# Value products in blocks of four key tiles, and row maxima from single banks between the exponential scores

## The diff under test

- The loop over pairs becomes a loop over groups of four key tiles. The eight exponential products and eight maxima products of a group follow each other in the order `mememememememmee` (m: one maxima product, e: one exponential product), cut to what is written below; the value products of the four tiles of the group before come behind them.
- A maxima product and its reduction now take one bank of 512 scores instead of a slot of two banks; four such banks are in turn. VectorE so has 32 reductions of 512 elements in a head instead of 16 of 1,024, and the running row maxima have four columns instead of two.
- Reciprocals, minus the maximum, its transpose, its split on GpSimd, the copies of the unnormalised output and of the sums, and the sums over keys are put at other places of the order.

```diff
+CHUNKS_PER_TILE = SEQ // 512
+CHUNKS_PER_HEAD = NQ * CHUNKS_PER_TILE
+FIRST_CHUNKS = 2 * (SLOTS + AHEAD)
+def maxima_until(n):
+    return n // 2 + 1 if n < FIRST_CHUNKS else FIRST_CHUNKS // 2 + n - FIRST_CHUNKS + 1
...
-    PAIRS = NT // 2
+    GROUP = 4
+    GROUPS = NT // GROUP
+    IN_STEP = "mememememememmee"
...
-    MAX_PAIR = (NT - AHEAD) // 2 - 1
-    TURN_PAIR, NORMALISE_ADD, SPLIT_ADD = MAX_PAIR + 1, 3, 5
-    TILE_SUM_PAIR, SUM_PAIR, COPY_PAIR = 1, 2, 3
-    INVERT_AFTER, INVERT_LAST_AFTER = (3, 4), (8, 10)
+    LAST_OF_NEXT = CHUNKS_PER_HEAD - 2 * AHEAD - 1
+    TURN_AFTER, NORMALISE_ADD, SPLIT_ADD = LAST_OF_NEXT + 6, 3, 4
+    RAW_TILE, COPY_TILE = GROUP, 2 * GROUP
+    INVERT_AFTER, INVERT_LAST_AFTER = (7, 9), (10, 12)
...
     def vector(dve):
+        def next_maximum(n):
+            h, r, c = n // CHUNKS_PER_HEAD, n % CHUNKS_PER_HEAD // CHUNKS_PER_TILE, n % CHUNKS_PER_TILE
+            dve.wait_ge(a_done, maxima_until(n))
+            dve.tensor_reduce(mx[:, h % 2, r, c:c + 1], p_a[:, n % 4, :], AX.X, ALU.max).then_inc(a_used, 1)
...
+        for h in range(H - 1):
+            for i in range(CHUNKS_PER_HEAD):
+                if chunk_ahead(h, i) is not None:
+                    next_maximum(chunk_ahead(h, i))
+                if h > 1 and i in INVERT_AFTER:
+                    invert_piece(h - 2, INVERT_AFTER.index(i))
+                if i == LAST_OF_NEXT:
+                    dve.wait_ge(a_used, maxima_until(CHUNKS_PER_HEAD * (h + 2) - 1))
                     minus_maximum(dve, h + 1, nm, mx, nm_done)
+                if i == TURN_AFTER:
                     turn_minus_maximum(dve, h + 1, m_parts, m_turned, m_split, m_turn, m_row)
...
     def tensor(pe):
-            wait(pe, a_used, SLOTS * h + r - 1)
-            max_scores(pe, r, p_a[:, r % 2], qa[u], ka[u], a_done)
+            pe.wait_ge(a_used, maxima_until(n - 4))
+            pe.matmul(p_a[:, n % 4, :], qa[u][0:ROWS, r * P:(r + 1) * P], ka[u][0:ROWS, c * 512:(c + 1) * 512],
+                      start=True, stop=True).then_inc(a_done, 1)
...
-            for j in range(PAIRS):
-                for c in range(2):
-                    exp_scores(h, 2 * j, c)
-                for kt in (2 * j, 2 * j + 1):
-                    if slot_of(h, kt):
-                        next_max_scores(*slot_of(h, kt))
...
-                for c in range(2):
-                    exp_scores(h, 2 * j + 1, c)
...
-                if PAIRS * h + j > 0:
-                    values_of_pair(PAIRS * h + j - 1)
-                if j == TILE_SUM_PAIR and h > 0:
-                    sum_tiles(h - 1)
-                if j == SUM_PAIR and h > 0:
-                    sums_added_up(h - 1)
+            for step in range(GROUPS):
+                halves, places = iter(range(2 * GROUP * step, 2 * GROUP * (step + 1))), 0
+                for kind in IN_STEP:
+                    if kind == "e":
+                        exp_scores(h, *divmod(next(halves), 2))
+                        continue
+                    if h < H - 1 and chunk_ahead(h, PLACES * step + places) is not None:
+                        next_max_scores(chunk_ahead(h, PLACES * step + places))
...
+                    places += 1
...
+                if step == 1 and h > 0:
+                    pe.wait_ge(o_raw_done, h)
+                    sums_added_up(h - 1)
+                if step == 2 and h > 0:
+                    pe.wait_ge(den_copied, h)
+                if GROUPS * h + step > 0:
+                    values_of_group(GROUPS * h + step - 1)
+                if step == 0 and h > 0:
+                    sum_tiles(h - 1)
```

More of the change, by code:

```diff
@@ L219, in maximum @@
 def maximum(dve, h, r, scores, mx, used):
-    dve.tensor_reduce(mx[:, h % 2, r // 2, r % 2:r % 2 + 1], scores, AX.XY, ALU.max).then_inc(used, 1)
+    dve.tensor_reduce(mx[:, h % 2, r // 2, 2 * (r % 2):2 * (r % 2) + 2], scores, AX.X, ALU.max).then_inc(used, 1)
 STAT1, SCALE1, QUANT, XQT, SCALED, STAT2, Y, YT, LO = 1, 2, 2, 3, 4, 5, 6, 6, 7
@@ L736, in attention @@
     o_out = T("o_out", [P, QC], F32)
-    p_a, p_b = banks[:, 0:4, :].rearrange("p (b c) q -> p b c q", b=2), banks[:, 4:4 + E_BANKS, :]
+    p_a, p_b = banks[:, 0:4, :], banks[:, 4:4 + E_BANKS, :]
     p_o, p_d = banks[:, 7, 0:QC], banks[:, 7, QC:2 * QC]
@@ L757, in attention @@
     O_HI_STEPS = range(2, 2 + len(O_PIECES))
-    LOW_PARTS_AT = {3: (0,), 4: (1,), 5: (2,), 6: (3,), 7: (4, 5)}
+    LOW_PARTS_AT = {7: (0,), 9: (1,), 11: (2,), 13: (3,), 15: (4, 5)}
     HI_TERMS, LOW_TERMS = range(2 * (KC - 1)), range(2 * (KC - 1), 3 * (KC - 1))
@@ L763, in attention @@
     EARLY_TERMS += [(g, i) for g in range(4, EARLY_BANKS) for i in (*HI_TERMS, *LOW_TERMS)]
-    FIRST_TERM_PAIR = 2
-    TERMS_PER_PAIR = BESIDE // (PAIRS - FIRST_TERM_PAIR)
+    FIRST_TERM_STEP = 1
+    PLACES = IN_STEP.count("m")
+    TERMS_PER_STEP = BESIDE // (GROUPS - FIRST_TERM_STEP)
     def o_piece(o, c, half):
@@ L775, in adds_until, with chunk_ahead @@
         return max(k - 1, 1 + (k in ODD))
-    def slot_of(h, kt):
-        ahead = SLOTS * (h + 1) + kt + AHEAD
-        return divmod(ahead, SLOTS) if ahead < SLOTS * H else None
+    def chunk_ahead(h, i):
+        n = CHUNKS_PER_HEAD * (h + 1) + 2 * AHEAD + i
+        return n if n < CHUNKS_PER_HEAD * H else None
     def sync(sp):
@@ L814, in vector @@
     def vector(dve):
-        def next_maximum(h, r):
-            dve.wait_ge(a_done, SLOTS * h + r + 1)
-            maximum(dve, h, r, p_a[:, r % 2], mx, a_used)
+        def next_maximum(n):
+            h, r, c = n // CHUNKS_PER_HEAD, n % CHUNKS_PER_HEAD // CHUNKS_PER_TILE, n % CHUNKS_PER_TILE
+            dve.wait_ge(a_done, maxima_until(n))
+            dve.tensor_reduce(mx[:, h % 2, r, c:c + 1], p_a[:, n % 4, :], AX.X, ALU.max).then_inc(a_used, 1)
         def add_tile(k):
@@ L840, in invert_piece @@
             dve.reciprocal(rden[:, cols], den[:, cols]).then_inc(inverted, 1)
-        for h in range(H):
-            for j in range(PAIRS):
-                for kt in (2 * j, 2 * j + 1):
-                    if slot_of(h, kt):
[L846 to L852, removed]
+        for h in range(H - 1):
[6 more added lines that the diff above has]
+                    dve.wait_ge(a_used, maxima_until(CHUNKS_PER_HEAD * (h + 2) - 1))
                     minus_maximum(dve, h + 1, nm, mx, nm_done)
-                if j == TURN_PAIR and h + 1 < H:
+                if i == TURN_AFTER:
                     turn_minus_maximum(dve, h + 1, m_parts, m_turned, m_split, m_turn, m_row)
[L856 to L861, removed]
+        h = H - 1
+        for kt in range(NT):
+            if kt in (3, 4):
+                invert_piece(h - 2, kt - 3)
+            if kt in INVERT_LAST_AFTER:
+                invert_piece(h - 1, INVERT_LAST_AFTER.index(kt))
+            if kt in LAST_ADDS:
+                add_tile(kt)
+            for n in LOW_PARTS_AT.get(kt, ()):
+                low_part(n)
         dve.wait_ge(o_hi_done, len(O_PIECES) + 1)
@@ L884, in scalar @@
                 for c in range(2):
-                    if kt == 2 and c == 0 and h > 0:
+                    if kt == RAW_TILE and c == 0 and h > 0:
                         wait(act, o_norm, h - 2)
                         act.wait_ge(pv_done, NT * h)
+                        act.wait_ge(tile_summed, len(PE_TILES) * h)
                         act.activation(o_raw[:, (h - 1) % 2], p_o, ACT.Copy).then_inc(o_raw_done, 1)
-                    if kt == 2 * COPY_PAIR and c == 0 and h > 0:
+                    if kt == COPY_TILE and c == 0 and h > 0:
                         wait(act, inverted, PIECES * (h - 1))
                         act.wait_ge(den_done, h)
+                        act.wait_ge(pv_done, NT * h + GROUP)
                         act.activation(den[:], p_d, ACT.Copy).then_inc(den_copied, 1)
@@ L951, in tensor, with next_max_scores @@
     def tensor(pe):
-        def next_max_scores(h, r):
+        def next_max_scores(n):
+            h, r, c = n // CHUNKS_PER_HEAD, n % CHUNKS_PER_HEAD // CHUNKS_PER_TILE, n % CHUNKS_PER_TILE
             u = h % U
-            if r == 0 and h >= FIRST:
+            if n % CHUNKS_PER_HEAD == 0 and h >= FIRST:
                 pe.wait_ge(qk_loaded[u], 16 * N_LOADS * (h // U + (u >= FIRST)))
-            wait(pe, a_used, SLOTS * h + r - 1)
-            max_scores(pe, r, p_a[:, r % 2], qa[u], ka[u], a_done)
+            pe.wait_ge(a_used, maxima_until(n - 4))
+            pe.matmul(p_a[:, n % 4, :], qa[u][0:ROWS, r * P:(r + 1) * P], ka[u][0:ROWS, c * 512:(c + 1) * 512],
+                      start=True, stop=True).then_inc(a_done, 1)
         def exp_scores(h, kt, c):
@@ L967, in times_v @@
         def times_v(h, kt):
-            if kt == 0:
-                wait(pe, o_raw_done, h)
             pe.wait_ge(exp_done, 2 * (NT * h + kt + 1))
@@ L986, in early_term @@
             if g == 0 and i == 0:
-                pe.wait_ge(a_used, SLOTS * H)
+                pe.wait_ge(a_used, maxima_until(CHUNKS_PER_HEAD * H - 1))
```

(35 more changed lines are left out.)

## What the kernel has to compute

```python
x = x + 0.5 * ffn(layernorm(x))            # int8 weights, quantised activations
x = x + attention(layernorm(x))            # 16 heads of 32, 4 x 2048 tokens, rotary embedding
x = x + 0.5 * ffn(layernorm(x))

# attention, one head
scores = einsum('bhsd,bhed->bhse', q, k) / sqrt(32)
attn = softmax(scores, axis=-1)            # the true row maximum is subtracted
out = einsum('bhse,bhed->bhsd', attn, v)
```

## The kernel as it stood

| | |
|---|---|
| time, median of 3 runs | 681.04 us (680.59 to 681.83) |
| span of the profiled execution, slowest core | 680.2 us (cores 676.2 to 680.2) |
| its own granted TensorE clock, mean | 0.978 |
| busy, share of the span: TensorE products | 633.7 us, 93% |
| GpSimd | 528.9 us, 78% |
| VectorE | 498.6 us, 73% |
| ScalarE | 374.7 us, 55% |
| chain that ended last, share on TensorE | 85% |

### One profiled run, no edit

The page is one execution under the profiler, slowest core; times in us unless marked ns, Lnnn a source line. Parts: engine busy times, 40 slices in busy tenths (PEclk is TensorE's granted clock), DMA queues, the critical chain, the costliest instruction groups (busy, mean ns, idle before and its releaser), DMA issues.

```text
span 680.2 us, 15460 instructions; the slowest of 8 cores (676.2 to 680.2 us)
## 1 busy us (share of the span) xinstructions
PE 633.7 (93%) x4680; PEld 404.3 (59%) x4680; DVE 498.6 (73%) x689; ACT 374.7 (55%) x702; POOL 528.9 (78%) x311
## 2 busy tenths in 40 slices
PE   0689999989999999999999999999999999998975
PEld 0267777678866656665656656656656656455642
DVE  3887777638987677778787787787877777466685
ACT  2554333421257667666676676666766767755122
POOL 1966778835599999999999999898898998911345
PEclk9999999989999999999999999999999999998995
DMA  8910225373852230320312303303113000000012
GB/s 239 297 55 1 94 94 171 135 217 96 249 127 57 60 72 10 80 67 15 72 36 52 72 10 79 70 11 76 42 42 72 10 10 3 9 9 9 1 47 79
DMA packets 24336, 50.11 MB, mean 74 GB/s; under 512 B 4960, under 2 KB 7520, under 8 KB 22816
## 3 DMA queue, kind: packets, MB, share of 16 engines
q1 hardware_dynamic: 24256, 49.11, 26.1%
HBM read 31.79 MB, written 14.68 MB: 68 GB/s over the span
## 4 chain that ended last, share of the span: by engine, by line
PE 85%; issue 5%; DVE 4%; ACT 2%; DMA 2%; POOL 1%; SPq 1%; DVEq 0%; POOLq 0%; ACTq 0%
PE banks L964 21%; PE banks L972 19%; PE banks L177 16%; PE p_ps_unit L643 14%; PE banks L980 6%; DMA x<-in_x 2%; PE banks L997 2%; PE banks L1172 1%; PE p_ps_ffn_then_scores L122 1%; PE p_ps_yT_then_scores L669 1%; PE banks L122 1%; DVE p_x_normed L84 1%; PE p_ps_xqT L177 1%; ACT p_exponentials L904 1%; PE p_ps_xqT L107 1%
## 5 line engine op out<-in xcount | busy, mean ns | idle before, releaser
L904 ACT ACTIVATE p_exponentials<-banks 128x512 f32<-128x512 f32 x512 | 277.4, 596 | 129.2 <-PE banks L964 128.5
L220 DVE TENSOR_REDUCE maxima<-banks 128x1 f32<-128x1024 f32 x234 | 275.8, 1216 | 89.7 <-PE banks L177 89.7
L940 POOL TENSOR_TENSOR p_exp_sums<-p_exp_sums,p_exponentials 128x1024 f32<-128x1024 f32 x120 | 283.2, 2386 | 0.9 <-ACT p_exponentials L904 0.2
L972 PE MATMUL banks<-p_exponentials,v 128*32 128x256 f32 x2048 | 137.7, 387 | 0.0
L972 PEld LDWEIGHTS banks<-p_exponentials,v 128*32 128x32 f32 x2048 | 53.7, 109 | 68.4 <-issue 46.4
L964 PE MATMUL banks<-p_q_rows,p_k_rows 98*128 98x512 f32 x256 | 87.7, 424 | 1.9 <-ACT p_exponentials L904 1.9
L940 POOL TENSOR_TENSOR p_exp_sums<-p_exponentials 128x1024 f32<-128x1024 f32 x30 | 70.8, 2381 | 21.5 <-ACT p_exponentials L904 21.5
L964 PE MATMUL banks<-rows_of_head 98*128 98x512 f32 x256 | 86.8, 420 | 0.4 <-ACT p_exponentials L904 0.4
L177 PE MATMUL banks<-p_k_rows,p_q_rows 96*128 96x512 f32 x256 | 69.9, 394 | 0.0
L964 PEld LDWEIGHTS banks<-p_q_rows,p_k_rows 98*128 98x128 f32 x256 | 43.5, 189 | 35.8 <-issue 30.6
L964 PEld LDWEIGHTS banks<-rows_of_head 98*128 98x128 f32 x256 | 43.4, 188 | 31.7 <-issue 26.3
(11 more groups left out here) (133 smaller groups left out, 826.1 us busy)
## 6 DMA issues: line engine op xcount, KB each, us to landing
p_k_rows<-scratch_k SPq DMA_DIRECT2D x24, 256.0 KB, 4.4
rows_of_head<-scratch_k SPq DMA_DIRECT2D x21, 256.0 KB, 4.7
scratch_k<-p_rotated_hi SPq DMA_DIRECT2D x8, 512.0 KB, 2.9
scratch_k<-p_rotated_then_lo SPq DMA_DIRECT2D x8, 512.0 KB, 4.1
p_cos_sin_cos<-in_rope SPq DMA_DIRECT2D x4, 768.0 KB, 10.8
rows_of_head<-scratch_q SPq DMA_DIRECT2D x24, 128.0 KB, 4.9
p_q_rows<-scratch_q SPq DMA_DIRECT2D x24, 128.0 KB, 4.7
x<-in_x SPq DMA_DIRECT2D x8, 256.0 KB, 12.1
```

Source lines behind the costliest of these rows:

```text
L220: dve.tensor_reduce(mx[:, h % 2, r // 2, r % 2:r % 2 + 1], scores, AX.XY, ALU.max).then_inc(used, 1)
L904: act.activation(ex[:, kt % RING, c * 512:(c + 1) * 512], p_b[:, half % E_BANKS, :], ACT.Exp, scale=SCALE).then_inc(exp_done, 1)
L940: pool.tensor_tensor(dst, first, ex[:, k % RING, :], ALU.add).then_inc(added, 1)
L972: mm = pe.matmul(p_o[c * HD:(c + 1) * HD, :], v_all[:, kt, h * HD:(h + 1) * HD], ex[:, kt % RING, c * QC:(c + 1) * QC], start=(kt == 0), s ...
```

## A guess before measuring

TensorE was taken to bound the attention stage, with VectorE becoming tight. About 20 us saved by fewer changes of product kind, less 15 us of waits and delays, gave 5 us gained: 676 us, range 664 to 685.

## On the chip

New time over old: 1.0087, so slower.

The changed kernel takes 687.84 us (median of 5 runs), the kernel before beside it 680.96 us. The ratio is 1.0087, with a 95% interval of 1.0073 to 1.0101: slower by 0.9%. The range of the prediction ended at 685 us, and the sign was wrong. Two of the five runs had one die at a lower clock (706 and 733 us); ratio and interval leave them out, and the other three (685.8, 687.5 and 687.8 us) have a mean of 687.0 us, 6.0 us above the mean of 681.0 us of the kernel before.

The account below looks back on a forecast made before the run.

Parts of the forecast that it names:

- Going from scores to value products and back costs 0.3 us: TensorE in the attention stage: each change of product kind and back costs about 0.3 us extra.
- 64 changes fewer, 19 to 20 us less: Value blocks on TensorE: groups of four tiles save 4 changes a head, 64 in all, 19 to 20 us less.
- The second reciprocal costs 0.8 us in each of 13 heads: VectorE, second group: 0.94 us reciprocal after the second reduction costs TensorE about 0.8 us in 13 heads, 10 to 11 us.
- The transpose costs 3 us and small delays elsewhere perhaps 2 us: Transpose between the fourth group's first reductions costs TensorE 0.2 us in 15 heads; small delays elsewhere perhaps 2 us.
- just when TensorE gets there: Four banks: the eighth maxima product waits for the fourth reduction, about 3.1 us into the group, as TensorE arrives.
- Reductions of one bank follow each other at 0.6 us: VectorE: 512-element reductions overlap by some 0.08 us back to back; eight need about 4.8 of a group's 5.8 us.
- strongest way to the other side: VectorE reductions at 0.68 us instead of 0.6: TensorE waits 0.2 us more in 60 groups, 12 us, giving 687 us.
- GpSimd stays just under the new head: GpSimd's work, about 26.1 us in the early heads, was to stay just under the new head's time.

## Looking back

### Why the prediction was wrong

The main cause of the measured 0.9% loss: TensorE waits inside each head for VectorE, which empties the four single banks too late, above all because a reciprocal of 0.94 us stands between the second and the third reduction of the second group of four key tiles. These waits are 1.50 us a head (27.37 us, against 25.87 us in a kernel whose reductions read half of each bank), and the new order of TensorE's products saves only 1.15 us (27.02 us in the kernel before, less 25.87). With that one reciprocal moved to the end of the first group, where VectorE was idle, the kernel took 675.5 us, 0.8% faster than before.

Point by point, as the prediction put it:

- *Going from scores to value products and back costs 0.3 us.* Right. With the waits for VectorE gone a head of four value blocks took 25.87 us, and with the blocks cut in halves, eight of them, 27.21 us: 0.33 us for each change and back. The Trainium skill, page "TensorEngine Tiling (Array Packing)", section "Tiling Modes", says that a change of the tiling mode drains TensorE. The trace agrees: the value products use 32 columns of the array and the scores 128, and about 0.1 us is lost at each of three places around a block (in the kernel before, the two scores ahead of it take 0.56 us instead of 0.47, the block 1.00 us instead of the 0.88 when sums over keys follow, and the two scores behind it 0.57 us instead of 0.47).
- *64 changes fewer, 19 to 20 us less.* Too much. In the 13 steady heads it was 15 us, near the 16 that the price gives for them. Cut into halves the changed order was 0.19 us a head slower than the kernel before, which has as many blocks; this small price, most likely of the alternating scores, was left out. In the last head but one there is no maxima work for half of the time, and TensorE goes at ScalarE's pace: eight exponential products and their values take 5.57 us, where two pairs took 2 x 2.74 us before. From the sums of that head to those of the last, the kernel before needed 25.45 us and the changed one 26.4 us on a core whose clock stayed up. One price was used for heads of which some have another bound.
- *The second reciprocal costs 0.8 us in each of 13 heads.* Right: moving it alone took a head from 27.37 to 26.57 us.
- *The transpose costs 3 us and small delays elsewhere perhaps 2 us.* The small delays are the term of the sum that failed. With the reciprocal moved, the waits left are 0.70 us a head (26.57 less 25.87), 9 us instead of 5. Against the kernel with reductions of half width, the group with the transpose is 0.25 us longer (6.06 against 5.81 us), close to the 0.2 that was forecast; the other three are 0.16, 0.16 and 0.12 us longer (7.70, 5.97 and 6.83 us instead of 7.54, 5.81 and 6.71), 0.44 us together and 5.7 us in 13 heads, where 2 us were booked. The prediction had seen that the eighth maxima product gets its bank about 3.1 us into the group, "just when TensorE gets there", and then booked that as nearly nothing. Here such a tie between two engines was a small loss in every group.
- *Reductions of one bank follow each other at 0.6 us.* Right, 0.60 us. The prediction's strongest way to the other side had them at 0.68 us each, with 0.2 us of waiting in a group and 687 us. That time came out, but by luck: waits of about that size came in the groups while the reductions kept their 0.60 us, and the other terms were off as well.
- *GpSimd stays just under the new head.* It did not matter: with VectorE relieved, heads of 25.87 us ran with all of its work.
- Not in the prediction: TensorE's granted clock fell on five of eight cores in the last two heads, where long rows of exponential products at ScalarE's pace come together. The kernel before has falls as well, on three of eight cores and some 20 us later, in the last head. With the value products halved in these heads alone the falls there were gone and the kernel took 685.6 us, with an interval that overlaps that of the change; with the reciprocal moved too, they came back 20 us later and nothing was gained (675.9 against 675.5 us). What the moved falls cost the slowest core stays open.

The sum in measured terms: 15 us saved and 19.5 us of waiting in 13 heads give +4.5 us, near the 4.3 us by which the mean core got longer. The kernel is 6.0 us longer by its slowest core; the rest lies in the last heads and their clock and between the cores, and no run splits it.

### What to carry to other kernels

When a reordering makes one engine's stream denser, the slack of its partner has to be laid over the ring of buffers, place by place: an average of 83% (4.8 of 5.8 us) did not help, since a single 0.94 us instruction stood where only four small banks separated the two. Put the partner's odd jobs where it is already idle in the timeline (here a gap of 1.97 us, one instruction earlier), and read waits from the distance of starts: of 0.95 us lost in a group the trace named 0.36 us as a wait, and the rest stood in records that look busy. Price a per-group saving only in the groups that have that bound, and count a tie between two engines as a loss.

### What the hardware showed that I had not expected

- Two orders of the same products differ in the clock that is granted. In the last head but one, rows of four exponential products at ScalarE's pace (0.49 us each) between value blocks of 1.0 us kept 2.4 GHz in five profiles. Rows of eight between blocks of 1.9 us fell to 1.2 GHz in three profiles, on five, seven and four of eight cores, not on all, though all run the same program.
- Alternating between products of 96 and of 98 rows on every instruction costs little: 0.235 us from start to start, against 0.233 us for four of a kind, at most 0.19 us in a head.
- A fall of the clock that was avoided in one place can come back some 20 us later, behind the next wait of TensorE (2.2 us in the last head): on seven of eight cores with the reciprocal moved, but on only one of eight with the reciprocal in its place.
